# Another order of loads, stores and slots in a routed block of linear attention and eight experts

## What was changed

W1 is loaded after the first rows of modulation, and x and the modulation rows come per group, in the order in which they are used; one scratch tensor is cleared ahead of them. The periods have four slots in place of five, and `PLAN` is another: period 1 has no units, period 3 has 15, and 34 units in place of 31 stand behind the last period. In periods without units TensorE does 10, 10, 8 and 16 transposes of the identity in the four slots. SP reads the expert numbers of a whole chunk at once, without a bounds check, where it read up to four for each quad. Ahead of the first quad of chunks 0 and 2 all earlier results are stored before anything of the quad is staged; for chunks 1, 3 and 4 the order stays as it was. The final sums of groups 0 and 1 stand at a slot of periods 4 and 5, and the biases of the dense group are made within the last units. The bias of v comes from one matmul over four tiles, where four matmuls made it. VectorE takes the units of slot 0 ahead of the statistics of the second layer norm.

```diff
-PLAN = ((0, 0, 0, 0, 0), (0, 0, 0, 0, 3), (3, 3, 3, 3, 3), (3, 3, 3, 3, 0), (0, 0, 0, 0, 0), (0, 3, 3, 3, 3),
-        (3, 3, 3, 2, 0), (0, 3, 4, 4, 4))
-SLOT_COUNT = 5
+
+PLAN = ((0, 0, 0, 0), (0, 0, 0, 0), (4, 4, 4, 3), (4, 4, 4, 3), (0, 0, 0, 0), (4, 0, 4, 4), (4, 0, 4, 3), (4, 4, 4, 0))
+WARM = (10, 10, 8, 16)
+SLOT_COUNT = len(WARM)
+
+STAGED_EARLY = (1, 3, 4)
 
 GATHERS = ((), (), (), (0,), (1,), (), (), (2, 3), (4, 5, 6))
-FINALS = {29: 0, 32: 1, 70: 2, 74: 3, 92: 4, 94: 5, 97: 6}
+FINALS = {(4, 1): 0, (5, 2): 1}
+FINALS_BEHIND = {68: 2, 75: 3, 90: 4, 93: 5, 96: 6}
+
+BIAS_T, BIAS_MM = 84, 87
...
-            sp.dma_start(x_all[:, 0:J, :], x_dram[:, 0:J, :]).then_inc(in_x[0], 16)
+            def x_of(g):
+                tiles = slice(g * J, (g + 1) * J)
+                sp.dma_start(x_all[:, tiles, :], x_dram[:, tiles, :]).then_inc(in_x[g], 16)
+
+            def rows_of(g):
+                some = slice(g * BG, (g + 1) * BG)
+                sp.dma_start(rows[:, some].rearrange("p b m n -> p (b m n)"),
+                             mod_rows[some, :].rearrange("b n -> (b n)").partition_broadcast(P)).then_inc(rows_in[g], 16)
+
+            def clear(i):
+                wide = zeros[:].unsqueeze(1).to_broadcast([P, SLOTS // TG, TG])
+                sp.dma_start(h_slots[i].rearrange("(p a t) d -> p a (t d)", p=P, a=SLOTS // TG), wide).then_inc(cleared[i], 16)
+
+            x_of(0)
             sp.dma_start(watt[:].rearrange("p m n -> p (m n)"), w_att).then_inc(in_watt, 16)
-            sp.dma_start(x_all[:, J:2 * J, :], x_dram[:, J:2 * J, :]).then_inc(in_x[1], 16)
-            sp.dma_start(wall[:, :, 0:H], w1t.rearrange("p (e h) -> p e h", e=E)).then_inc(in_w1, 16)
+            x_of(1)
             sp.dma_start(b2_rows[:], b2[0:E, :]).then_inc(in_b2_rows, 16)
+            x_of(2)
+            sp.wait_ge(pool_const, 9)
+            clear(0)
             sp.wait_ge(rows_ready, 3)
             sp.dma_start(mod_rows, r_out[:].rearrange("b m d -> b (m d)")).then_inc(rows_stored, 16)
             sp.wait_ge(rows_stored, 16)
-
-            def rows_of(some, loaded):
-                sp.dma_start(rows[:, some].rearrange("p b m n -> p (b m n)"),
-                             mod_rows[some, :].rearrange("b n -> (b n)").partition_broadcast(P)).then_inc(loaded, 16)
-
-            rows_of(slice(0, BG), rows_in[0])
-            sp.dma_start(x_all[:, 2 * J:, :], x_dram[:, 2 * J:, :]).then_inc(in_x[2], 16)
-            rows_of(slice(BG, 2 * BG), rows_in[1])
-            sp.wait_ge(pool_const, 9)
-            wide = zeros[:].unsqueeze(1).to_broadcast([P, SLOTS // TG, TG])
-            sp.dma_start(h_slots[0].rearrange("(p a t) d -> p a (t d)", p=P, a=SLOTS // TG), wide).then_inc(cleared[0], 16)
-            rows_of(slice(2 * BG, B), rows_in[2])
-            sp.dma_start(wall[:, :, W2_AT:B2_AT], w2t.rearrange("p (e h) -> p e h", e=E)).then_inc(in_w2, 16)
+            rows_of(0)
+            rows_of(1)
+            sp.dma_start(wall[:, :, 0:H], w1t.rearrange("p (e h) -> p e h", e=E)).then_inc(in_w1, 16)
             sp.dma_start(wall[:, :, B2_AT:B1_AT],
                          b2[0:E, :].rearrange("e d -> (e d)").partition_broadcast(P).rearrange(
                              "p (e d) -> p e d", e=E)).then_inc(in_b2, 16)
-            sp.dma_start(h_slots[1].rearrange("(p a t) d -> p a (t d)", p=P, a=SLOTS // TG), wide).then_inc(cleared[1], 16)
+            x_of(3)
+            rows_of(2)
+            sp.dma_start(wall[:, :, W2_AT:B2_AT], w2t.rearrange("p (e h) -> p e h", e=E)).then_inc(in_w2, 16)
+            clear(1)
+            for g in range(3, G):
+                rows_of(g)
+                if g + 1 < G:
+                    x_of(g + 1)
+
+            experts = {}
...
                 sp.wait_ge(experts_known, quad.chunk + 1)
-                _, experts = nc.values_load_multi_w_load_instructions(
-                    tile_expert[0:1, quad.chunk, quad.first:quad.first + quad.size], engines=(mybir.EngineType.SP,),
-                    min_val=0, max_val=E - 1)
-                for i, e in enumerate(experts):
+                if quad.first == 0:
+                    _, experts[quad.chunk] = nc.values_load_multi_w_load_instructions(
+                        tile_expert[0:1, quad.chunk, 0:TILES[quad.chunk]], engines=(mybir.EngineType.SP,),
+                        min_val=0, max_val=E - 1, skip_runtime_bounds_check_because="a count of 0 to 7 experts")
+                for i, e in enumerate(experts[quad.chunk][quad.first:quad.first + quad.size]):
...
-            for q in range(len(QUADS)):
-                if q >= RING:
-                    store_y(q - RING)
+            kept = 0
+            for q, quad in enumerate(QUADS):
+                late = quad.first == 0 and quad.chunk not in STAGED_EARLY
+                for done in range(kept, q if late else max(kept, q - RING + 1)):
+                    store_y(done)
+                    kept = done + 1
                 stage(q)
-            for q in range(len(QUADS) - RING, len(QUADS)):
-                store_y(q)
+            for done in range(kept, len(QUADS)):
+                store_y(done)
...
                 normalise_x2(p)
+                h2T_of(p)
                 ffn(p, 2)
-                h2T_of(p)
-                ffn(p, 3)
                 if p + 2 < G:
                     h1_of(p + 2)
                 shares_of(p)
-                ffn(p, 4)
+                ffn(p, 3)
...
+            def take_combT():
                 dve.wait_ge(comb_T, 1)
                 nc.vector.tensor_copy(combT[:], bank_e[0:E, :]).then_inc(combT_done, 1)
+
+            def start_sums():
+
                 dve.wait_ge(b2_mm, 1)
...
+                    if u == BIAS_T:
+                        take_combT()
+                    if u == BIAS_MM + 1:
+                        start_sums()
+                    if u in FINALS_BEHIND:
+                        finish(FINALS_BEHIND[u])
+                if (period, slot_no) in FINALS:
+                    finish(FINALS[period, slot_no])
...
+                ffn(p, 0)
                 measure_x2(p)
-                ffn(p, 0)
                 if p + 1 < G:
                     v_of(p + 1)
-                shift_of(p)
                 if p + 2 < G:
                     measure_in(p + 2)
+                shift_of(p)
                 ffn(p, 1)
                 if p + 1 < G:
                     mask_scores(p + 1)
-                ffn(p, 2)
                 if p + 2 < G:
                     normalise_in(p + 2)
                 if p != DENSE:
                     h2_of(p)
+                ffn(p, 2)
+                route(p)
...
-                for j in range(J):
-                    cols = slice(j * D, (j + 1) * D)
-                    mm(bank_b[:, cols], ones_bf[0:3, :], bv_parts[0:3, :], stop=False)
-                    last = mm(bank_b[:, cols], h1[:, j * P:(j + 1) * P], watt[:, 3, :], start=False)
+                mm(bank_b[:].rearrange("p (j d) -> p j d", j=J), ones_bf[0:3, :],
+                   bv_parts[0:3, :].unsqueeze(1).to_broadcast([3, J, D]), stop=False)
+                for j in range(J):
+                    last = mm(bank_b[:, j * D:(j + 1) * D], h1[:, j * P:(j + 1) * P], watt[:, 3, :], start=False,
+                              stop=j == J - 1)
                 last.then_inc(v_mm, 1)
...
+                    if u == BIAS_T:
+                        transpose_comb()
+                    if u == BIAS_MM:
+                        biases_of_dense()
+                if period < G and not any(PLAN[period]):
+                    keep_warm(WARM[slot_no])
...
                     scores_of(p + 1)
+                transpose_x2(p)
                 ffn(p, 2)
-                transpose_x2(p)
-                ffn(p, 3)
                 logits_of(p)
                 if p + 2 < G:
                     transpose_in(p + 2)
-                ffn(p, 4)
-                if p == DENSE:
-                    biases_of_dense()
-                else:
+                ffn(p, 3)
+                if p != DENSE:
                     counts_of(p)
```

More of the change, by code:

```diff
@@ L254, in adaln_block @@
             "in_columns in_rows in_wmod_a in_wmod_b in_watt in_w1 in_w2 in_b2 in_b2_rows")
-        in_x = [sem(f"in_x{i}") for i in range(3)]
-        rows_in = [sem(f"rows_in{i}") for i in range(3)]
+        in_x = [sem(f"in_x{g}") for g in range(G)]
+        rows_in = [sem(f"rows_in{g}") for g in range(G)]
         cleared = [sem(f"cleared{i}") for i in range(2)]
@@ L285, in adaln_block @@
         out_dram = out.rearrange("(n p) d -> p n d", p=P)
-        finals_order = [FINALS[u] for u in sorted(FINALS)]
+        finals_order = [*FINALS.values(), *FINALS_BEHIND.values()]
         block = ctx.enter_context(nc.Block())
@@ L296, in rows_loaded @@
         def rows_loaded(engine, g):
-            engine.wait_ge(rows_in[min(g, 2)], 16)
+            engine.wait_ge(rows_in[g], 16)
         def gathers_before(g):
@@ L354, in _ @@
             sp.wait_ge(in_w1, 16)
+            sp.wait_ge(in_w1, 16)
```

(35 more changed lines are left out.)

## What the kernel has to compute

```python
mod = (silu(c) @ wmod).reshape(16, 6, 1, 128)
sa, ca, ga, sb, cb, gb = (mod[:, i] for i in range(6))
ga, gb = (sign(g) * maximum(abs(g), 0.25) for g in (ga, gb))

h = layernorm(x) * (1 + ca) + sa                     # x: 16 x 256 x 128
q, k = relu(h @ W_q.T + b_q), relu(h @ W_k.T + b_k)
v, A = h @ W_v.T + b_v, sigmoid(h @ W_a.T + b_a)
wk = k * exp(reverse_cumsum(log(A + 1e-6)))
scores = where(tril, q @ wk.T, 0)
x = x + ga * (scores @ v) / (scores.sum(-1) + 1e-6)

h = layernorm(x) * (1 + cb) + sb
w, idx = top_k(h @ Wg.T + bg, 2)                     # 8 experts
w = softmax(w)
y[e] = relu(h @ W1[e].T + b1[e]) @ W2[e].T + b2[e]   # 128 -> 256 -> 128
x = x + gb * sum_of_the_two_chosen(w * y)
```

## The kernel as it stood

| | before |
|---|---|
| time, median of 3 runs | 343.66 us (341.03 to 344.95) |
| the profiled execution | 343.02 us, span 340.8 us |
| TensorE matmuls (PE) busy | 253.0 us, 74% |
| VectorE (DVE) / ScalarE (ACT) / GpSimd (POOL) busy | 163.4 / 136.1 / 129.2 us |
| granted TensorE clock, mean | 0.844 of full |
| the same in 110 to 170 us / 160 to 200 us / 256 to 302 us | 0.74 / 0.67 / 0.96 |
| DMA engines' busy share in 160 to 200 us / 256 to 302 us | 0.57 / 0.89 |
| SP waits for the scatters of h | 46.0 us in 4 waits |
| POOL waits for results to be stored, at its gathers | 36.5 us in 2 waits |
| matmuls of the dense units | 306.1 to 336 us, granted clock 0.99 |

### Profiler output for the unedited kernel

How to read it: one execution, slowest core, us unless ns; L and a number is a source line. 1 busy time by engine, 2 the same in 40 slices (tenths; PEclk the granted TensorE clock), 3 DMA queues, 4 the chain that set the end, 5 groups by cost and what they waited for, 6 DMA issues and landing times.

```text
span 340.8 us, 4852 instructions
## 1 busy us (share of the span) xinstructions
PE 253.0 (74%) x1467; PEld 202.9 (60%) x1467; DVE 163.4 (48%) x659; ACT 136.1 (40%) x358; POOL 129.2 (38%) x150
## 2 busy tenths in 40 slices
PE   5778593597987993952963098699479877899992
PEld 5255463485976792531653086669469767786672
DVE  3747885365537255855600356504531443024645
ACT  1412423343745183231230355227066365556550
POOL 5101156037100072477105500773177730277720
PEclk9979678589979597695769579759699997999999
DMA  6399961875784110231498156252997999842312
GB/s 196 136 313 437 353 251 50 282 261 182 248 273 162 33 40 23 95 123 46 164 322 264 31 202 217 75 204 92 312 311 254 297 311 358 259 115 74 87 48 62
DMA packets 52746, 64.44 MB, mean 189 GB/s; under 512 B 4568, under 2 KB 36320, under 8 KB 52592
## 3 DMA queue, kind: packets, MB, share of 16 engines
q1 hardware_dynamic: 44320, 54.21, 47.4%
q0 software_dynamic: 3584, 7.35, 7.2%
q10 hardware_dynamic: 4816, 2.58, 2.6%
HBM read 19.30 MB, written 14.91 MB: 100 GB/s over the span
## 4 chain that ended last, share of the span: by engine, by line
PE 21%; SPq 11%; issue 9%; POOL 8%; DVE 6%; DMA 4%; ACT 4%; POOLq 0%; DVEq 0%
PE y L907 9%; PE hidden L907 7%; SPq L341 5%; POOL h_slots L416 4%; POOL yg L428 3%; SPq L337 3%; SPq L351 2%; DMA xg<-h_slots 2%; SPq L344 2%; ACT relu L524 1%; DMA y_slots<-yq 1%; PE bank_b L907 1%; PE bank_e L907 1%; PE hidden L1012 1%; ACT xn L488 1%
## 5 line engine op out<-in xcount | busy, mean ns | idle before, releaser
L907 PE MATMUL y<-wst,relu 128*128 128x128 f32 x364 | 64.6, 304 | 28.3 <-ACT relu L524 19.3
L416 POOL DMA_INDIRECT h_slots<-h,slot x56 | 55.3, 988 | 77.6 <-issue 48.8
L524 ACT ACTIVATE relu<-hidden,wst 128x128 f32<-128x128 f32 x182 | 56.0, 365 | 50.5 <-PE hidden L907 47.8
L428 POOL DMA_INDIRECT yg<-y_slots,slot x56 | 53.6, 957 | 53.9 <-DMA y_slots<-yq 36.5
L907 PEld LDWEIGHTS y<-wst,relu 128*128 128x128 f32 x364 | 53.3, 210 | 32.9 <-ACT relu L524 23.4
L907 PE MATMUL hidden<-xgT,wst 128*128 128x128 f32 x364 | 63.9, 304 | 5.5 <-issue 4.1
L907 PEld LDWEIGHTS hidden<-xgT,wst 128*128 128x128 f32 x364 | 54.6, 215 | 8.1 <-issue 5.0
L762 DVE TENSOR_TENSOR yq<-y,wst 128x512 f32<-128x512 f32 (+1 forms) x24 | 15.9, 663 | 52.5 <-PE y L907 52.5
L404 POOL TENSOR_TENSOR rstd<-var_eps,half_power 128x4 f32<-128x4 f32 x8 | 8.3, 1032 | 47.5 <-DVE var_eps L587 47.5
L515 ACT COPY xgT<-hidden 128x512 f32<-128x512 f32 (+1 forms) x24 | 13.5, 562 | 24.3 <-PE hidden L1012 22.5
L1012 PE MATMUL hidden<-ident,xg 128*128 128x128 f32 x91 | 17.5, 324 | 7.3 <-DMA xg<-h_slots 7.3
(11 more groups left out here) (142 smaller groups left out, 380.4 us busy)
## 6 DMA issues: line engine op xcount, KB each, us to landing
wst<-wall SPq DMA_DIRECT2D x91, 321.0 KB, 3.2
xg<-h_slots SPq DMA_DIRECT2D x19, 256.0 KB, 3.9
y_slots<-yq SPq DMA_DIRECT2D x19, 256.0 KB, 3.3
h_slots<-zeros SPq DMA_DIRECT2D x2, 1536.0 KB, 11.4
rows<-mod_rows SPq DMA_DIRECT2D x1, 3072.0 KB, 15.3
out_dram<-x_all ACTq DMA_DIRECT2D x7, 256.0 KB, 2.4
wall<-w1t_dram SPq DMA_DIRECT2D x1, 1024.0 KB, 9.9
rows<-mod_rows SPq DMA_DIRECT2D x2, 512.0 KB, 6.7
```

The lines of the kernel that those rows point to most:

```text
L416: nc.gpsimd.indirect_dma_start(h_slots[c % 2], bass.IndirectOffsetOnAxis(ap=slot[:, g, j, k:k + 1], axis=0), h2[:, g % 4, j, :], None).the ...
L428: nc.gpsimd.indirect_dma_start(yg[:, g % 2, j, k, :], None, y_slots[c], bass.IndirectOffsetOnAxis(ap=slot[:, g, j, k:k + 1], axis=0)).then ...
L524: last = nc.scalar.activation(relu[:, u % 2, hb, 0:P], ps[:, hb * P:(hb + 1) * P], ACT.Relu, bias=staged[:, hb:hb + 1])
L907: return nc.tensor.matmul(dst, lhsT, rhs, start=start, stop=stop)
```

## A guess before measuring

The prediction took a chain through engines that work in order as the bound, with two soft places, period 5 and the end of the routed work: 343.7 - 16 - 9 + 3 - 2 = 320 us, between 306 and 334.

## Measured

New time over old: 0.927, so faster.

| | before | after |
|---|---|---|
| time, median of 3 runs | 343.66 us (341.03 to 344.95) | 317.47 us (317.14 to 319.95) |
| ratio to before, 95% interval | | 0.927 (0.916 to 0.938) |
| span of the profiled execution | 340.8 us | 314.8 us |
| TensorE matmuls busy | 253.0 us | 243.7 us |
| granted TensorE clock, mean | 0.844 | 0.919 |

The change is faster by 26.2 us by the medians, and by 7.3% by the ratio.

What follows compares the result with a forecast made beforehand.

Steps and rivals of the forecast that it cites:

- two main terms: SP's late stores in period 5, 16 us off, and its expert-number reads at the end of routed work, 9 us off.
- The late stores: Period 5: with chunk 1's stores ahead of chunk 2's staging, group 1's gather starts as scatters end, saving 16 of 18.0 us.
- The new plan's slot 0: Period 5: slot 0 now waits for scattered rows, one reason only 16 of the 18.0 us were counted.
- The reads of expert numbers: End of routed work: without most reading between store and weight copy, 1.5 us less in each of about six quads, 9 us.
- Three more units behind the last period: After the last period: three added units give 3 us back.
- The extra transposes: Three periods, 44 each: about 40 us of TensorE, mostly while it waits; net gain 2 us from a higher clock.
- Nothing from the rest: Prologue: its new order gains nothing, as its first units move a period later.
- The strongest way to the other side: Attention: 40 us of transposes lie in the chain ahead of its matmuls, reads were hidden: 371 us; slower by over 1%: 0.04.

## Review

### Why the prediction was right, and where its terms were off

The main cause of the measured gain is what SP, which works in order, no longer puts ahead of others. Two edits to SP's program alone, finished results stored before the next chunk is staged and one read of expert numbers per chunk, took the kernel before from 341.6 to 322.2 us: 19.4 us (17.2 us by the ratio), where the whole change brought it from 343.7 to 317.5 us, by 26.2 us. The prediction was 320 us, in a range of 306 to 334 us. Its two main terms name the mechanisms that the runs show; that it came so near is in part luck, as two errors cancel, told below.

- **The late stores, said to give 16 us.** The step: the last results of chunk 1 were stored between the stagings of chunk 2, the gather of group 1 waited 18.0 us for them, and through GpSimd's order the layer norm of period 5 waited 21.6 us. Right in mechanism and nearly in size, for the old plan of units. With the early stores alone on the kernel before, the stretch between the layer norms of periods 4 and 5 fell from 45.2 to 27.5 us and the time by 14.8 us. With the old order put back in the changed kernel the gather waited 15.9 us again, but the time rose by 7.9 us only.
- **The new plan's slot 0.** The prediction counted it as 2 us off the 18.0. The trace shows that it is more: TensorE waits 3.5 and 3.4 us there for rows of the chunk whose scatters have just ended, v, the next group's value matrix, can be made only at 169.2 us, and VectorE reaches the layer norm at 171.3 us, though its `rstd` was ready at 162.9 us. That is why undoing the stores in the changed kernel cost only half of the wait: a second wait let VectorE go on only 6.6 us before the first would have. The clock cost something on top: after 10.0 us without work TensorE ran at 0.50 of its clock for the next units, where it had 1.00, and in the profiled executions the next layer norm came 9.8 us late.
- **The reads of expert numbers, said to give 9 us: 1.5 us in each of about six quads at the end.** The sum was nearly right, its spread over the quads wasn't. With the reads per quad, and their bounds check, put back in the changed kernel the time rose by 8.0 us, so they were not hidden. The last three steps of SP from store to store took 6.9 in place of 5.3 us, 4.8 us in all. The three steps ahead of them took 19.3 against 19.8 us: nothing is gained there, as SP without the reads waits for results instead. The rest lies earlier; the stretch between the layer norms of periods 5 and 6 took 37.3 in place of 34.6 us. On the kernel before the cheaper reads alone gave 6.4 us, and in the stretch between periods 6 and 7, not in the last one.
- **The two together.** The sum took them at 25 us; the kernel with both and nothing else gained 19.4 us by the medians, and at most 21 us by the ratio's interval. So the terms were too large as a sum. A part of it is seen: with the early stores alone, 3.4 us of what they gain are lost again behind period 5.
- **Three more units behind the last period, said to cost 3 us.** The last stretch of the changed kernel is 91.9 us, and 89.2 us with the two edits to SP's program alone. That is 2.7 us more, near the forecast, but other parts of the change lie between these two kernels too.
- **The extra transposes, said to give 2 us net.** Without them the changed kernel took 319.2 us, 1.7 us more, inside the spread of the runs, so neither the size nor the sign of this term is shown. They raised the granted clock of periods 0 and 1 from 0.74 to 0.95, and those two periods took 37.8 in place of 39.5 us; in period 4 they gained nothing (28.7 against 28.1 us).
- **Nothing from the rest.** This step failed. For the new plan, the slots, the prologue and the transposes the prediction had 3 us lost and 2 us gained, a cost of 1 us. They gain: the changed kernel is 4.7 us faster by the median than the one with the two edits to SP's program alone, and 6.8 us if each is set against the kernel before beside it. How much it is stays open within a few us; the two profiled executions are only 1.1 us apart (314.8 against 315.9 us), but that of the kernel with the two edits is the fastest of its four runs. This gain and the excess of the two terms above nearly cancel, and the sum came out 2.5 us off. Which part of the plan carries the gain wasn't tried. Between these two kernels the stretch from period 1 to 2, which has no units any more, is 7.1 us shorter, but its units are done later, and the stretch from period 5 to 6 is 7.0 us longer.
- **The strongest way to the other side,** that the 40 us of transposes lie in the chain, did not happen. All 147 transposes of the identity cover 22.9 us, and without them TensorE was busy for only 24.4 of the 39.5 us of periods 0 and 1 and 12.6 of the 28.1 us of period 4. The other half of it, that the reads were hidden, fell with the 8.0 us that putting them back cost.

### What to carry to other kernels

Where an engine's queue works in order, look for finished work that stands behind a wait for something else: a store needs nothing once its result is there, and it may hold a gather, and through the gather a small operation on which the next stage hangs. Read such a wait to its end before pricing it: with the gather waiting 15.9 us for a store the time moved by 7.9 us, as another wait ended 6.6 us ahead of it. And count the clock: an idle stretch of 10.0 us left TensorE at half of its clock for the work behind it. Where a queue paces a stage, count what lies between its transfers too, and look where the queue already waits for others: the reads of expert numbers were worth 8.0 us, but nothing in the steps in which the queue would otherwise have waited for results.

### What the runs showed of the hardware

- With a read of three or four expert numbers and its bounds check, 2.0 to 2.8 us lay between a store and the next copy in the four places shown; with one read of fifteen numbers without the check it was 2.1 us, and 0.2 us at the quad shown that read nothing. How much is the check and how much the number of reads wasn't separated.
- With the late stores put back in the changed kernel, TensorE was idle for 10.0 us in period 5. Its granted clock over the next stretch was 0.50, which is the 1.2 GHz level, and groups of four matmuls of 128 x 128 took 1.06 us; in the changed kernel it was 1.00, the 2.4 GHz level, and they took 0.61 us.
- Transposes of the identity raise the granted clock of TensorE. With 44 of them in each of periods 0 and 1 the granted clock over those periods was 0.95 of the 2.4 GHz level, and 0.74 without them, which is a mix of 1.2 and 2.4 GHz. In period 4 it was 0.70 and 0.62. The Trainium skill, "TensorE: Matmul & The Clock Gate", Part 4: PE-mode transpose, states that the full clock doesn't engage for transposes, as they don't count as activity in the same way. The measurement here differs for these float32 transposes, and it decides.
- Near the end the DMA engines are probably the next limit; no run tried it. From 227 to 267 us of the kernel after they are 0.97 busy and move 330 GB/s, and two copies of rows stand in the chain of waits that ended last, one of 6.20 us from 224.22 and one of 5.09 us from 261.51 us.
